# Expert pairs counted through all blocks and spread evenly, and high and low bias rows in one matmul

**Profiler page.** The page is one execution under the profiler, slowest core; times in us unless marked ns, Lnnn a source line. Parts: engine busy times, 40 slices in busy tenths (PEclk is TensorE's granted clock), DMA queues, the critical chain, the costliest instruction groups (busy, mean ns, idle before and its releaser), DMA issues.

```text
span 1283.2 us, 24147 instructions
## 1 busy us (share of the span) xinstructions
PE 1140.8 (89%) x7496; PEld 969.2 (76%) x7496; DVE 947.2 (74%) x2068; ACT 681.0 (53%) x1938; POOL 692.6 (54%) x422
## 2 busy tenths in 40 slices
PE   5677774999969999699899999999999999999998
PEld 3344453888858888589888888899788888888886
DVE  4999989879888898888746454545777766677765
ACT  4444442566645666365564646454355555555554
POOL 6889997987879887898730110101033333333311
PEclk9977755889988999889999999999999999999999
DMA  3733423878748886479866365653011111111100
GB/s 107 233 127 118 137 98 100 268 247 263 248 125 253 278 273 213 154 242 284 281 219 188 95 190 162 192 166 88 29 34 33 34 34 34 33 34 34 34 9 17
DMA packets 134399, 183.21 MB, mean 143 GB/s; under 512 B 11073, under 2 KB 68737, under 8 KB 134274
## 3 DMA queue, kind: packets, MB, share of 16 engines
q1 hardware_dynamic: 129154, 169.10, 42.2%
q0 software_dynamic: 5120, 12.59, 3.0%
HBM read 146.00 MB, written 35.65 MB: 142 GB/s over the span
## 4 chain that ended last, share of the span: by engine, by line
PE 69%; DVE 17%; issue 4%; ACT 3%; POOL 3%; DMA 0%; DVEq 0%; ACTq 0%; POOLq 0%
PE ZB L1419 12%; PE YB L1433 9%; PE YD L1474 5%; PE ZD L1433 4%; PE ZD L1385 4%; PE ZD L1386 4%; PE ZD L1387 3%; DVE q_sb L1026 3%; PE YB L1474 3%; DVE s L1001 3%; PE MC L1381 3%; PE MA L1381 2%; PE ZB L1385 2%; PE ZB L1386 2%; PE ZB L1387 2%
## 5 line engine op out<-in xcount | busy, mean ns | idle before, releaser
L757 ACT ACTIVATE hid<-ZB,w2b 128x128 f32<-128x128 f32 x768 | 216.0, 376 | 122.9 <-PE YB L1433 72.4
L622 POOL TENSOR_TENSOR prod<-q_sb,kv_sb 128x2048 f32<-128x2048 f32 x48 | 216.4, 4510 | 47.0 <-DVE q_sb L1026 37.4
L1419 PE MATMUL ZB<-bt,w1b 128*128 128x128 f32 x1536 | 216.8, 288 | 13.3 <-ACT hid L757 12.6
L634 POOL TENSOR_TENSOR prod<-s,kv_sb 128x2048 f32<-128x2048 f32 x48 | 215.7, 4511 | 15.6 <-DVE q_sb L1026 15.1
L1419 PEld LDWEIGHTS ZB<-bt,w1b 128*128 128x128 f32 x1536 | 200.0, 203 | 17.2 <-issue 16.8
L609 POOL TENSOR_TENSOR rstd<-ve,neghalf 128x4 f32<-128x4 f32 x64 | 66.2, 1034 | 269.7 <-DVE ve L944 268.5
L666 POOL TENSOR_TENSOR own_prod<-own_prod,prod 128x512 f32<-128x512 f32 x44 | 56.5, 1283 | 205.8 <-ACT prod L789 205.8
L1228 DVE TENSOR_TENSOR prod<-own_prod,ZD 128x512 f32<-128x512 f32 x102 | 69.9, 685 | 102.4 <-ACT own_prod L779 67.8
L1433 PE MATMUL YB<-w2b,hid 128*128 128x128 f32 x1024 | 143.4, 285 | 0.0
L1433 PEld LDWEIGHTS YB<-w2b,hid 128*128 128x128 f32 x1024 | 131.0, 197 | 13.7 <-ACT hid L757 9.7
L779 ACT ACTIVATE own_prod<-ZD 128x512 f32<-128x512 f32 x102 | 61.0, 598 | 108.1 <-PE ZD L1387 107.5
(11 more groups left out here) (276 smaller groups left out, 2464.7 us busy)
## 6 DMA issues: line engine op xcount, KB each, us to landing
w2b<-in_w SPq DMA_DIRECT2D x96, 516.0 KB
w1b<-in_w SPq DMA_DIRECT2D x96, 512.0 KB, 4.8
xb<-xs SPq DMA_DIRECT2D x96, 128.0 KB, 3.2
ctx_t<-in_ctx SPq DMA_DIRECT2D x24, 256.0 KB, 3.0
x2d<-x2s SPq DMA_DIRECT2D x48, 128.0 KB, 4.9
x<-in_x SPq DMA_DIRECT2D x16, 256.0 KB, 3.7
xs<-zrow SPq DMA_DIRECT2D x4, 1024.0 KB, 6.1
xrow<-in_x SPq DMA_DIRECT2D x16, 256.0 KB, 3.7
```

The lines of the kernel that those rows point to most:

```text
L622: pool.tensor_tensor(out=prod[:, t % 2, :].rearrange("p (h e d) -> p h e d", h=HEADS, e=HEADS), in0=q.unsqueeze(2).broadcast_to([P, HEADS, ...
L634: pool.tensor_tensor(out=prod[:, (t + 1) % 2, :].rearrange("p (h d e) -> p h d e", h=HEADS, e=HEADS), in0=s0[:, t, :, :].unsqueeze(2).broa ...
L757: act.activation(hid[n % 2][:, j, k * RT:(k + 1) * RT], ZB[j // 2][:, at:at + RT], ACT.Relu, bias=w2b[t % 3][:, k, e, FJ * D + j:FJ * D + ...
L1419: last = pe.matmul(ZB[j // 2][:, at:at + RT], w1b[t % 2][:, k, e, j * P:(j + 1) * P], bt[t % 2][:, k * RT:(k + 1) * RT], start=True, stop= ...
```

**Starting point.**

| | us |
|---|---|
| median of 3 runs | 1283.58 (1282.25 to 1286.18) |
| the profiled execution | 1285.38 |
| its span, first to last instruction | 1283.2 |
| PE busy | 1140.8 (89%) |
| PE weight loads | 969.2 (76%) |
| DVE busy | 947.2 (74%) |
| ACT busy | 681.0 (53%) |
| POOL busy | 692.6 (54%) |
| mean granted clock of TensorE | 0.931 of full |

**Computes.**

```
x = x + tanh(g_x[0]) * attention_over_heads(layernorm(x), ctx)     # layer 0: each token attends
                                                                   # among its own 16 heads of 8
h = mod(int(xn[:, 0] + xn[:, 1]), 8);  experts h and h+1 (mod 8)   # xn = layernorm(x)
x = x + tanh(g_f[0]) * 0.5 * sum over both experts of
        relu(xn @ W1[e] + b1[e]) @ W2[e] + b2[e]                   # 128 -> 512 -> 128
x = x + tanh(g_x[1]) * (A @ lang_value + A @ (A.T @ vis_value))    # A = softmax(vis_key lang_key.T)
x = x + tanh(g_f[1]) * (8 gated experts, top 2, + 2 shared ones)   # silu(x w1) * (x w3) @ w2
```

**Change tried.** First, the places of all 48 pairs become one run of 4 x 48 numbers. Within a block they are spread evenly over the 64 halves: 12 full places to each 16 halves (positions k = 0, 1, 2, 4, 5, 6, 8, 9, 10, 12, 13, 14), the last places' outputs of a block beside the first inputs of the next. The last block keeps its 4 places to 4 halves. `START`, `C0` and the number of halves are the same numbers as before; the last place moves from half 356 to 357. Of block 2's 48 full places, 36 lie at or before half 278 in the old order and 30 in the new. Second, SP asks for each pair's rows, W1 and W2 at its own half (7, 4 and 5 places ahead), so a block's first loads are no longer issued together. Third, `bias_rows_of` becomes one matmul with 2 rows (high and low). Fourth, b2 is split once into high and low parts in float32r, kept in HBM, loaded as 4 rows a tile, and the 256-wide bias matmul of a pair becomes float32r. A few small instructions at the start serve this: one memset and one select on POOL, one copy on ACT, one subtraction on DVE, three small DMAs.

```diff
-SPAN = [4 * n + LEAD + TRAIL for n in PAIRS]
-PLACE = {}
-_end = -1
-for _b, _n in enumerate(SPAN):
-    _first = max(START[_b], _end + 1)
-    _room = START[_b + 1] - _first if _b + 1 < len(BLOCKS) else _n
-    for _i in range(_n):
-        PLACE[_first + (_i * _room // _n if _room > _n else _i)] = _b, _i - LEAD
...
+PLACE, HALF_OF = {}, {}
+for _b, _n in enumerate(PAIRS):
+    _room = max(START[_b + 1] - START[_b], 4 * _n) if _b + 1 < len(BLOCKS) else 4 * _n
+    for _i in range(4 * _n):
+        HALF_OF[4 * PAIR0[_b] + _i] = START[_b] + 4 + _i * _room // (4 * _n)
...
+def asked(t, places):
+
+    return max(HALF_OF.get(4 * t - places, 0), START[PBLOCK[t]] - 3)
+
+
+XB_AT, W1_AT, W2_AT = ([asked(t, places) for t in range(NPAIRS)] for places in (7, 4, 5))
...
-        bias_raw = sb("bias_raw", [1, BG])
-        ones_r, bias_hi, bias_lo = sb("ones_r", [1, P], F32R), sb("bias_hi", [1, BG], F32R), sb("bias_lo", [1, BG], F32R)
+        minus = sb("minus", [2, 1])
+        ones_r, bias_hi, bias_two = sb("ones_r", [4, P], F32R), sb("bias_hi", [2, BG], F32R), sb("bias_two", [2, BG], F32R)
+        b2_hi, b2_lo = sb("b2_hi", [E0 + 1, D], F32R), sb("b2_lo", [E0 + 1, D], F32R)
...
-        b2b = [sb(f"b2b{i}", [2, SUB, D]) for i in range(3)]
+        b2b = [sb(f"b2b{i}", [4, SUB, D], F32R) for i in range(3)]
...
-                    sp.dma_start(b2b[t % 3][:, k, :], bias2[bass.ds(h, 2)]).then_inc(ld_w2[t % 3].sem, 16)
+                    sp.dma_start(b2b[t % 3][:, k, :].bitcast(F32), b2_d[bass.ds(h, 2)].rearrange("e a d -> (e a) d")).then_inc(ld_w2[t % 3].sem, 16)
...
+                if half == 22:
+                    sp.wait_ge(s_act0, 3)
+                    sp.dma_start(b2_d[:, 0, :], b2_hi[:].bitcast(F32)).then_inc(st_b2, 16)
+                    sp.wait_ge(s_dve0, DVE_CONSTS)
+                    sp.dma_start(b2_d[:, 1, :], b2_lo[:].bitcast(F32)).then_inc(st_b2, 16)
...
-                if half in BEGIN:
-                    t = PAIR0[BEGIN[half]]
-                    load_pair(t)
-                    load_w1(t)
-                    load_w2(t)
...
+                for t in range(NPAIRS):
+                    if t == 0 and half == XB_AT[t]:
+                        sp.wait_ge(st_b2, 32)
+                    if half == XB_AT[t]:
+                        load_pair(t)
+                    if half == W1_AT[t]:
+                        load_w1(t)
+                    if half == W2_AT[t]:
+                        load_w2(t)
...
-                    pe.matmul(b[:, 0:SUB * RT], ones[0:2, :], b2b[t % 3][:, :, :].rearrange("e k d -> e (k d)"), start=True, stop=False)
+                    pe.matmul(b[:, 0:SUB * RT], ones_r[:], b2b[t % 3][:, :, :].rearrange("e k d -> e (k d)"), start=True, stop=False)
...
-                for n_, part in enumerate((bias_hi, bias_lo)):
-                    pe.matmul(out_, ones_r[:], part[:, at:at + n].unsqueeze(1).broadcast_to([1, times, n]), start=(n_ == 0), stop=False)
+                pe.matmul(out_, ones_r[0:2, :], bias_two[:, at:at + n].unsqueeze(1).broadcast_to([2, times, n]), start=True, stop=False)
```

More of the change, by code:

```diff
@@ L60 @@
 LEAD, TRAIL = 3, 6
-SPAN = [4 * n + LEAD + TRAIL for n in PAIRS]
 START = [16 * (last + 3) + 12 for last in LAST]
-PLACE = {}
-_end = -1
-for _b, _n in enumerate(SPAN):
-    _first = max(START[_b], _end + 1)
-    _room = START[_b + 1] - _first if _b + 1 < len(BLOCKS) else _n
-    for _i in range(_n):
-        PLACE[_first + (_i * _room // _n if _room > _n else _i)] = _b, _i - LEAD
-    _end = max(PLACE)
-    if _b + 1 < len(BLOCKS):
-        START[_b + 1] = max(START[_b + 1], _end + 1)
+PLACE, HALF_OF = {}, {}
[3 more added lines that the diff above has]
+        HALF_OF[4 * PAIR0[_b] + _i] = START[_b] + 4 + _i * _room // (4 * _n)
+    if _b + 1 < len(BLOCKS):
+        START[_b + 1] = max(START[_b + 1], START[_b] + _room)
+for _i in range(LEAD):
+    HALF_OF[_i - LEAD] = START[0] + _i
+for _i in range(TRAIL):
+    HALF_OF[4 * NPAIRS + _i] = HALF_OF[4 * NPAIRS - 1] + _i + 1
+PLACE = {half: i for i, half in HALF_OF.items()}
 C0 = []
 for _c in range(NC):
-    _ready = max(h for h, (b, _) in PLACE.items() if b == BLOCK_OF[_c]) // 2 + 7
+    _ready = HALF_OF[4 * (PAIR0[BLOCK_OF[_c]] + PAIRS[BLOCK_OF[_c]]) - 1 + TRAIL] // 2 + 7
     C0.append(max(_ready, C0[-1] + 8 if C0 else 8 * (NC + 1)))
@@ L80 @@
 EXPERTS_END = max(PLACE)
-BEGIN = {min(h for h in PLACE if PLACE[h][0] == b) - 3: b for b in range(len(BLOCKS))}
+def asked(t, places):
+    return max(HALF_OF.get(4 * t - places, 0), START[PBLOCK[t]] - 3)
+XB_AT, W1_AT, W2_AT = ([asked(t, places) for t in range(NPAIRS)] for places in (7, 4, 5))
 XB = 4
@@ L147, in place @@
         return None
-    b, i = PLACE[half]
-    i -= back
-    return (PAIR0[b] + i // 4, i % 4) if 0 <= i < 4 * PAIRS[b] else None
+    i = PLACE[half] - back
+    return (i // 4, i % 4) if 0 <= i < 4 * NPAIRS else None
 def at_place(half, back, wanted):
@@ L706, in weights @@
                 act.activation(wg_high[:, E1:2 * E1], ws[:, WG:WSMALL], ACT.Copy, scale=0.0)
-                act.activation(wg_high[:, 0:E1], ws[:, WG:WSMALL], ACT.Copy).then_inc(s_act0, 1)
+                act.activation(wg_high[:, 0:E1], ws[:, WG:WSMALL], ACT.Copy)
+                act.wait_ge(ld_b2, 16)
+                act.activation(b2_hi[:], b2_raw, ACT.Copy).then_inc(s_act0, 1)
                 act.wait_ge(s_g, 32)
@@ L792, in _ @@
             act.wait_ge(s_pool, 4)
-            act.activation(ones_r[:], ones[0:1, :], ACT.Copy)
+            act.activation(ones_r[:], ones[0:4, :], ACT.Copy)
             act.wait_ge(s_bias, 16)
-            act.activation(bias_hi[:], bias_raw[:], ACT.Copy).then_inc(s_act0, 1)
+            act.activation(bias_hi[:], bias_raw, ACT.Copy).then_inc(s_act0, 1)
             for half in range(2 * TICKS):
@@ L909, in consts @@
                 step(dve.memset(sm("eps"), EPS))
+                dve.wait_ge(s_pool, 12)
                 dve.wait_ge(s_act0, 1)
-                step(dve.tensor_tensor(out=bias_lo[:], in0=bias_raw[:], in1=bias_hi[:].bitcast(F32), op=ALU.subtract))
+                step(dve.scalar_tensor_tensor(out=bias_two[:], in0=bias_hi[:].bitcast(F32), scalar=minus[:, 0:1], in1=bias_raw, op0=ALU.mult, op1=ALU.add))
             def later_consts():
@@ L927, in later_consts @@
                 step(dve.tensor_tensor(out=wg_parts[:, E1:2 * E1], in0=ws[:, WG:WSMALL], in1=wg_parts[:, 0:E1].bitcast(F32), op=ALU.subtract))
+                step(dve.tensor_tensor(out=b2_lo[:], in0=b2_raw, in1=b2_hi[:].bitcast(F32), op=ALU.subtract))
                 dve.wait_ge(s_dve0, DVE_CONSTS)
```

27 lines of the change are left out of this document (10 added, 17 removed).

**Outcome.** The kernel now needs 1.5% less time.

The changed kernel takes 1263.56 us (median of 4 runs, 1258.29 to 1265.46) against 1282.91 for the kernel before in the same comparison (4 runs): a ratio of 0.9845 with an interval of 0.9802 to 0.9888, 19.4 us less. It is faster by more than 0.3%, and the time lies in the range 1240 to 1274, but 8.6 us above the forecast of 1255 and just outside the likeliest case's own range. The profiled execution took 1265.46 with a span of 1263.7; the forecast of the span was 1254. The 9.7 us between them are what the experiments had to find. The four runs spread over 7.2 us, and the profiled one is the slowest of them.

What follows compares the result with a forecast made beforehand. PE was taken to bound the dense stages. From a span of 1283.2, minus 4 before half 102, minus 28 in eleven stages, plus 3 behind them, gave 1254, so a median of 1255 us; 8-in-10 range 1240 to 1274.

Steps and rivals of the forecast that it cites:

- likeliest case: Whole kernel: the forecast of 1255 us, with its own range 1246 to 1263; chance 0.50.
- What bounded the kernel: Eleven stages, halves 102 to 278: PE limits three stages of four, with 37.9 of 38.4 us busy in a full one.
- Part 1, the bias rows: PE's bias matmuls, 4 in each stage: one of two goes, saving 0.32 us each, 1.3 us a stage.
- The 4 us before half 102: Stretch before the experts run: bias matmuls around wo and kv0 save 4 us, bounds 1 and 6.
- Part 2, b2: PE's b2 bias matmul of a pair: 0.62 us falls to 0.20, 0.42 saved x48, 20 us of PE.
- Part 3, the even spread: Eleven stages: PE needs 31.4 us in every stage, POOL and DVE take over; 404.5 against 432.6, 28 us less.
- the rival by which POOL is all that is left: Eleven stages: plain 34.6, table 38.6, first 35.5, so 389.5 us; total 1238; chance 0.12.
- the edits taken as nothing: SP's new load order, start instructions and b2 rows: about 0, at most 2 us at half 22; block-start row wait shrinks.
- What comes back: Behind half 278: six moved places add 11.4 us, less 6.9 and 1.5; 3 us more, ends 0 and 5.
- PE's waits stay: Stages: PE drops to 1.2 GHz after waits; plain 37.3, table 41.5, first 37.5, total 1269; chance 0.26.
- The slower case: Stages: PE's clock falls for long in every one, plain 40, table 43.6; total 1295; chance 0.06.
- The gain is only moved: Stages shorten only by six places, about 11 us, which return behind half 278; total 1281; chance 0.06.

Runs made afterwards that it cites:

- early gathers: Changed kernel with the four gathers of the first cross-attention chunk moved to half 225 in POOL's program; 1260.49 us, ratio 0.9814.
- wo first: Changed kernel with PE's wo and kv1 ahead of the expert input at k=5; 1261.79 us, ratio 0.9823.
- W1 first: Changed kernel with W1 of the first pair of blocks 1 to 3 asked before that pair's rows; 1264.03 us, ratio 0.9838.
- the three together: Changed kernel with early gathers, wo first and W1 first in one kernel; 1254.66 us, ratio 0.9760.
- The four edits together: Changed kernel with early gathers, wo first, W1 first and the operands in PSUM; 1249.34 us, ratio 0.9731.
- the operands in PSUM: Changed kernel with the operands of L961 (first cross-attention chunk) and of a block's COPY (L1068) moved from SBUF to PSUM; 1257.33 us, ratio 0.9785.

**Why the prediction was right or wrong.**

**What bounded the kernel: right.** PE was the limit in the dense stages, and both ways of relieving it shortened them, but for one table stage with the bias edits alone. DVE's work in a plain stage is 33.2 us as forecast, its wait before the mark 0.76 where 0 to 1.5 was allowed.

**Part 1, the bias rows: direction right, size off.** The row of the very instruction was the wrong one to take. A lone float32r matmul between others costs 0.42 us, the pair cost 0.66, so 0.24 is saved and not 0.32; at half clock 0.42 and not 0.56. 0.24 was the lower bound given. By the page's 0.216 for 512 columns (the Trainium skill, "TensorE: Matmul & The Clock Gate", "Back-to-back issue gap") it would have been nearer than by the row I took. The 4 us before half 102 were 1.6: the mark is at 206.56 instead of 208.16. That stretch doesn't follow PE: from the first mark to this one are 142.7 us in the changed kernel (206.56 - 63.86), and 142.7 again in the runs with the bias edits alone, the early gathers, wo first, W1 first and the three together, whatever they did to single stages. With the old bias rows it is 144.5, before and with the places alone. So 1.8 was to be had of PE there and the rest was never on the path. With 4 memsets more a stage on POOL it became 146.8, which points to POOL as the limit.

**Part 2, b2: the same.** 0.31 us is left of 0.62, not 0.20; the value lies between the bounds of 0.12 and 0.32, at the high one. With part 1 this is 4 x 0.08 + 3 x 0.11 = 0.65 us of the 1.1 by which PE's busy time in a plain stage (32.5) is above the forecast of 31.4.

**Part 3, the even spread.** Against the forecast of each kind of stage:

| stages | forecast | measured | difference |
|---|---|---|---|
| first expert stage | 36.5 | 39.0 | +2.5 |
| five plain | 180.0 | 172.0 | -8.0 |
| two with a block's start | 72.0 | 77.9 | +5.9 |
| two with the table | 80.0 | 79.2 | -0.8 |
| the last | 36.0 | 47.6 | +11.6 |
| eleven | 404.5 | 415.7 | +11.2 |

*Plain stages.* 34.6 is the low end given, and the fifth with its 33.6 is below it. The 1 us allowed for mutual waits isn't there. POOL's 34.7 from the earlier trace rows was the right row: POOL's own period is 34.5, and the rival by which POOL is all that is left describes these stages.

*Block starts.* The step that failed stands among the edits taken as nothing: SP's order. The wait for the rows was to shrink. Rows and W1 are both late, for SP's requests for the rows wait for the last scatter and W1 stands behind them. That rows or W1 would release PE was named as a sign of being wrong only for the middle of a block, with no price at its start. Putting W1 first took 1.4 off the first of them; for the second no single edit's share is shown. The four edits together brought them to 34.0 and 34.7.

*The last stage.* This is the largest miss, and no step of the prediction had it: I counted it as a plain one, although 4 gathers of POOL and the first norm of cross attention lie in it. The two edits that undo it show its parts: early gathers take 5.9 off, the operands in PSUM 3.8. In the trace of before the same gathers stood there, and nobody waited for them, since DVE came later. The parts alone (41.4 and 42.3) were spared much of it: DVE waited 2.81 and 1.89 for the rows and the TENSOR_SCALAR lasted 0.81 and 0.88 us in these, against 4.19 and 3.86. How long that instruction is kept out depends on where in POOL's product it begins, and the change moved it to just behind the start of one. The clock of 0.82 is one of the signs that the prediction named (under 0.9), but half clock by itself did not make the stage: it is 0.84 with the operands in PSUM, where the stage is 3.8 us shorter.

*The first expert stage.* DVE's wait for the row load (4.05 before) is gone, as predicted; what stands in its place is a wait of 3.68 for wo. PE ran at a clock of 0.60 over the stage and waited 5.40 for the first `xb`, much as before (0.63 and 5.28). With all four edits the stage is 36.7, with wo first alone 37.9, with the operands in PSUM alone 38.4. Which of them did it isn't settled: with the bias edits alone it was 36.7 too, with a wait of 1.34 for the row load.

**What comes back: too high by 3.9.** From the last mark to the end it is 641.5 us, 0.9 less than before, where 3 more was forecast. (With the early gathers, with W1 first and with the operands in PSUM, which change nothing behind this mark, it is 641.47, 641.54 and 642.45, so 1 us of it can be chance.) The two parts alone split it: the bias edits 637.1, 5.3 less (forecast 6.9); the places 646.4, 4.0 more (forecast 9.9). The busy time from the last mark to the end, before and with the places alone, tells more:

```profile
sum 642.40, PE 610.59 PEld 536.46 DVE 396.10 ACT 350.36 POOL 152.46; mean PE 305.30 PEld 268.23 DVE 198.05 ACT 175.18 POOL 76.23
```

```profile
sum 646.40, PE 618.97 PEld 546.96 DVE 398.43 ACT 358.31 POOL 152.46; mean PE 309.49 PEld 273.48 DVE 199.21 ACT 179.16 POOL 76.23
```

The six moved places brought 8.4 us of PE and not 11.4, and PE's empty time shrank by 4.4 (31.8 to 27.4), not by 1.5. What made a place cheaper here than 1.79 us isn't shown.

**The sum.** +2.4 in front, +11.2 in the stages, -3.9 behind: the 9.7 us that the span is over the forecast.

**The rivals.** "PE's waits stay", at 1269, was nearer to the time than to the mechanism: the plain stages are at 34.6 with the clock at 1.00, not 37.3, and the time came from other stages. That the time still lies within the range is in part luck: the plain stages came out 8.0 us below the forecast and the end 3.9, against misses of 11.6, 5.9, 2.5 and 2.4 the other way. The slower case had no part: the clock of the plain stages held. "The gain is only moved" fails on the marks.

**What to carry to other kernels.**

Price every stage with what is in it, the rare ones above all: the common stage of this kernel came out better than forecast, and the loss lay in the three at a boundary and the one in which another phase begins. When an engine is taken off the limit, list for each stage the three next ones; here they stood within 2 us of one another (PE 32.5, DVE 33.8, POOL 34.5), two edits with the same target did not add, and four small ones with different targets added. A short instruction that lasts many times its usual time, and ends as another engine's long one ends, is worth an experiment of its own: this one was worth more than any other of the four edits.

**What the runs showed of the hardware.**

A DVE instruction can be held for several us by a product on POOL. `TENSOR_SCALAR nmean<-mv` over 128x4, read from SBUF beside POOL's products in the last stage, took 0.19, 0.44, 0.81, 0.88, 3.05, 3.27, 3.86 and 4.15 us in different kernels; the COPY of 128x8 took up to 2.27. With the operand in PSUM both took 0.16. The Trainium skill ("SBUF — State Buffer", section "Who interferes with whom") says that DVE and GpSimd share a port pair as an exclusive lock, that copies and tensor_scalar can take it, and that whoever comes second is shut out for the whole instruction; the traces agree, with those 3.86 us. The same section's rule that a tensor_reduce never contends agrees too: L1044 lasted 2.23 to 2.29 us in each of its 64 times, most of them beside a product of POOL.

A float32r bias matmul of 512 columns costs 0.42 us between float32 matmuls, 0.34 and 0.32 as two of them in a row and 0.24 in a long row of its kind. Over the 0.24 the pair has 0.34 + 0.32 - 2 x 0.24 = 0.18 us, and the lone one has 0.42 - 0.24 = 0.18 as well. So by these figures the extra cost comes once in either case, and half of the pair is not half of the time. The lone one has 2 rows and the others 1 and 128; what the rows do wasn't tested apart.
